# Last attention of a four-batch transformer stack: the first head's scores from the projected halves, ahead of the values, and its rows of maxima ahead of the second pair's loads

**Trace summary.** The page is one execution under the profiler, slowest core; times in us unless marked ns, Lnnn a source line. Parts: engine busy times, 40 slices in busy tenths (PEclk is TensorE's granted clock), DMA queues, the critical chain, the costliest instruction groups (busy, mean ns, idle before and its releaser), DMA issues.

```text
span 4116.2 us, 54578 instructions
## 1 busy us (share of the span) xinstructions
PE 3507.9 (85%) x21230; PEld 1928.5 (47%) x21230; DVE 2197.6 (53%) x5106; ACT 1534.0 (37%) x2374; POOL 273.6 (7%) x227
## 2 busy tenths in 40 slices
PE   7787887887797589998889898898988989889899
PEld 5333333433332378886445344463344543444534
DVE  7664664673664346665643535635447255374343
ACT  5344243334334234443542223523324332254322
POOL 0000010001001134443000000000000000000000
PEclk9899899898898789999999999998999999999989
DMA  7402300410320487775111302113021021201130
GB/s 280 106 10 71 109 10 18 155 16 7 129 52 2 76 261 217 227 230 153 22 27 27 68 1 63 27 26 67 2 53 35 2 42 53 47 17 27 27 68 11
DMA packets 201960, 292.35 MB, mean 71 GB/s; under 512 B 92844, under 2 KB 159038, under 8 KB 184960
## 3 DMA queue, kind: packets, MB, share of 16 engines
q1 hardware_dynamic: 184677, 268.27, 24.6%
q0 software_dynamic: 17024, 20.53, 2.5%
HBM read 210.06 MB, written 77.23 MB: 70 GB/s over the span
## 4 chain that ended last, share of the span: by engine, by line
PE 58%; DVE 22%; ACT 7%; DMA 6%; issue 4%; SPq 1%; POOL 1%; another core or an unknown queue 0%; ACTq 0%; DVEq 0%; POOLq 0%
PE ps L877 7%; DVE max_parts L2058 5%; PE ps L827 5%; PE ps L1398 5%; PE ps L829 5%; PE ps L828 5%; PE ps L1015 3%; PE ps L1244 3%; PE ps L1251 3%; PE ps L975 3%; PE ps L1137 2%; PE ps L998 2%; DMA q_stack<-in_exp_W 2%; PE ps L1172 2%; ACT arena L1509 2%
## 5 line engine op out<-in xcount | busy, mean ns | idle before, releaser
L877 PE MATMUL ps<-ternary_W,ident 128*128 128x512 f16 x2260 | 681.0, 417 | 132.2 <-ACT arena L1636 39.5
L2058 DVE TENSOR_REDUCE max_parts<-ps 128x1 f32<-128x512 f32 (+3 forms) x768 | 384.2, 550 | 202.5 <-PE ps L978 123.2
L1509 ACT ACTIVATE arena<-ps 128x256 f32<-128x256 f32 (+7 forms) x512 | 318.6, 650 | 451.3 <-PE ps L998 249.2
L877 PEld LDWEIGHTS ps<-ternary_W,ident 128*128 128x128 f16 x2260 | 227.2, 105 | 452.7 <-issue 151.9
L1978 DVE CAST arena<-arena 128x256 f16<-128x256 f32 (+3 forms) x424 | 159.3, 376 | 254.1 <-ACT arena L1673 135.2
L1575 ACT ACTIVATE arena<-ps 77x1024 f32<-77x1024 f32 x192 | 190.4, 1016 | 194.3 <-PE ps L1164 191.5
L975 PE MATMUL ps<-k_stack,q_stack 96*128 96x512 f16 (+3 forms) x576 | 196.0, 377 | 69.8 <-DVE max_parts L2058 33.8
L2494 DVE TENSOR_REDUCE max_parts<-ps 128x1 f32<-128x512 f32 x256 | 169.7, 688 | 160.6 <-PE ps L1371 158.1
L1738 ACT ACTIVATE arena<-ps 128x1024 f32<-128x1024 f32 x128 | 130.5, 1023 | 332.9 <-PE ps L1387 332.9
L1980 DVE TENSOR_TENSOR arena<-arena 128x256 f16<-128x256 f32 (+3 forms) x424 | 245.9, 580 | 14.7
L1398 PE MATMUL ps<-arena 128*96 128x512 f32 x512 | 246.1, 592 | 1.7 <-ACT arena L1738 1.7
(11 more groups left out here) (442 smaller groups left out, 7302.9 us busy)
## 6 DMA issues: line engine op xcount, KB each, us to landing
arena<-scr_expert_weights SPq DMA_DIRECT2D x52, 1024.0 KB
k_stack<-scr_expert_weights SPq DMA_DIRECT2D x26, 1024.0 KB
q_stack<-in_exp_W SPq DMA_DIRECT2D x16, 1024.0 KB
scr_expert_weights<-k_stack SPq DMA_DIRECT2D x16, 1024.0 KB, 4.9
q_stack<-scr_q SPq DMA_DIRECT2D x108, 128.0 KB, 3.8
scr_q<-arena SPq DMA_DIRECT2D x48, 256.0 KB, 2.3
k_stack<-scr_q SPq DMA_DIRECT2D x72, 128.0 KB, 4.7
scr_q<-arena SPq DMA_DIRECT2D x16, 512.0 KB, 4.3
```

The lines of the kernel that those rows point to most:

```text
L877: pe.matmul(s[:, 0:CH], ident[:], Wq1[:, 0, 0:CH], start=True, stop=True)
L1509: act.activation(PR[:, n % NP, kt * P:T], slot(L, "ST", g, kt, j)[:, kt * P:T], ACT.Exp).then_inc(*did("act", L, "exp", g, kt, j))
L2058: dve.tensor_reduce(mpart[:, j * NT + t, c:c + 1], slot(L, "S", g, t, j, c)[:, 0:n], AX, ALU.max).then_inc(*frees("dve", L, "S", g, t, j, c))
```

**Timings so far.**

- median of 3: 4128.05 us (4118.94 to 4129.86)
- profiled execution: 4118.32 us, span 4116.2 us
- mean granted TensorE clock: 0.931 of full speed
- busy in the span: TensorE 3507.9 us (85%), VectorE 2197.6 us (53%), ScalarE 1534.0 us (37%)
- first and last transpose of maxima: 2335.7 and 4063.7 us, 16 in all: 4 heads in 4 batches

**Reference program.**

```python
def _L3_ffn_ref(x, Wq, bq, Wk, bk, Wv, bv, Wr, br, Wo, bo):
    N_HEAD, N_ACTIVE, D_MODEL, D_ATTN = (16, 4, 256, 64)
    dist = softmax(mean(x @ Wr + br, axis=1), axis=-1)
    top_vals, top_idx = top_k(dist, K)
    ...
    Q, Kt, V = (proj(Wq, bq), proj(Wk, bk), proj(Wv, bv))
    Qk = take_along_axis(Q, idx, axis=1) * g    # and Kk, Vk in the same way
    scores = einsum('bksd,bktd->bkst', Qk, Kk) / sqrt(64)
    attn = softmax(scores, axis=-1)
    out = einsum('bkst,bktd->bksd', attn, Vk)
    return out.transpose(0, 2, 1, 3).reshape(B, S, K * dh) @ Wo + bo
```

**Modification.** The first head's scores are taken from the halves in SBUF (`qhl`, `khl`; high times high, high times low, low times high) and no longer from the stacks. The value tiles, of the same eight matmuls each, become steps of the attention: the scores come first, then two value tiles, the transpose of the maxima, and the other six. The waits for the stacks move to the turned scores. Sixteen fill matmuls go. SyncE sends the first head's maxima after it has written the second pair's halves and before it loads the second pair's stacks.

```diff
-    steps = [("S", 0, t, c) for t in range(NT) for c in range(2)] + [("MT", 0)]
+    steps = [("S", 0, t, c) for t in range(NT) for c in range(2)]
+    steps += [("V", 0), ("V", 1), ("MT", 0)] + [("V", t) for t in range(2, NT)]
...
                 for m in range(KD):
                     spill("F3", m)
+                    if m:
+                        max_rows("F3", 0)
                     for n, (dst, src) in enumerate([(QS[0:DS, 0], d_q[0]), (QS[DS:P, 0], d_q[1]), (KS[0:DS, 0], d_k[0]),
                                                     (KS[DS:P, 0], d_k[0]), (QS[0:DS, 1], d_q[0]), (KS[0:DS, 1], d_k[1])]):
...
-                max_rows("F3", 0)
...
-                pe.wait_ge(*of("dve", "F", "bv_lo"))
-                for t in range(NT):
-                    s = claim("S", "F3", "v", t)
...
-                pe.wait_ge(*of("ld_const", 4))
                 for step in last_attention_steps():
                     if kind == "S":
                         if t == 0 and c == 0:
-                            pe.wait_ge(*of(f"ld_stack{h // 2}", "F3", 5))
+                            pe.wait_ge(*(of(f"ld_stack{h // 2}", "F3", 5) if h else of("dve", "F3", "klo", 0)))
                         s = claim("S" if h else "SB", "F3", "S", h, t, c)
+                        if h == 0:
+                            for a, b_ in ((0, 0), (0, 1), (1, 0)):
+                                mm = pe.matmul(s[:], qhl[0:DS, a, 0, t * P:(t + 1) * P], khl[0:DS, b_, 0, c * CH:(c + 1) * CH], start=a + b_ == 0, stop=a == 1)
+                            mm.then_inc(*did("pe", "F3", "S", h, t, c))
+                            continue
...
+                    elif kind == "V":
+                        t = step[1]
+                        s = claim("S", "F3", "v", t)
+                        pe.wait_ge(*of("dve", "F", "bv_lo"))
...
                     elif kind == "MT":
                         s = claim("S", "F3", "MT", h)
-                        busy(s, 0 if h else 6)
...
                     elif kind == "ST":
                         if kt == 0:
-                            busy(s, 0 if h else 10)
+                            pe.wait_ge(*of("ld_const", 4))
+                            pe.wait_ge(*of(f"ld_stack{h // 2}", "F3", 5))
                             pe.wait_ge(*of(f"ld_m{h % 2}", "F3", h, 1))
```

More of the change, by code:

```diff
@@ L1372, in _ @@
                                   start=False, stop=True).then_inc(*did("pe", "F3", "S", h, t, c))
+                    elif kind == "V":
+                        t = step[1]
+                        s = claim("S", "F3", "v", t)
+                        pe.wait_ge(*of("dve", "F", "bv_lo"))
+                        for k in range(KD):
+                            split3(s[:, 0:D], parts(XT, k, slice(t * P, (t + 1) * P)), (Wsel[:, 2, 0, k, :], Wsel[:, 2, 1, k, :]), k == 0, False)
+                        pe.matmul(s[:, 0:D], ident[0:1, 0:1].to_broadcast([1, P]), bvh[:, 0, :], start=False, stop=False)
+                        pe.matmul(s[:, 0:D], ident[0:1, 0:1].to_broadcast([1, P]), bvh[:, 1, :], start=False, stop=True).then_inc(*did("pe", "F3", "v", t))
                     elif kind == "MT":
                         s = claim("S", "F3", "MT", h)
-                        busy(s, 0 if h else 6)
                         pe.wait_ge(*of("dve", "F3", "negm", h))
@@ L1724, in _ @@
                 act.wait_ge(*of("dve", "F3", "ones"))
[L1725 to L1730, removed]
                 n = 0
                 for step in last_attention_steps():
-                    if step[0] == "ST":
+                    if step[0] == "V":
+                        t = step[1]
+                        act.wait_ge(*of("pe", "F3", "v", t))
+                        act.activation(VP4[:, t, :, 0:DS], slot("F3", "v", t)[:, 0:D].rearrange("p (h d) -> p h d", d=DS), ACT.Copy,
+                                       scale=1.0 / WS).then_inc(*did("act", "F3", "vp", t))
+                        released(("F3", "v", t), "act", ("F3", "vp", t))
+                    elif step[0] == "ST":
                         _, h, kt = step
```

**Predicted.** It took a chain of waits in each batch (halves, trip into the stacks, sixteen reductions, maxima) as the bound, not one engine. Turned scores 2.7 us earlier per batch, 10.8 us over four, gave 4117 us, from 4106 to 4129.

**After the run.** Run time went up by 0.82%.

The changed kernel takes 4157.79 us (median, 4145.12 to 4173.98) against 4125.7 us before (4114.25 to 4131.52): the ratio is 1.0082, 95% interval 1.0065 to 1.0100, so it is slower by 0.8%. The profiled execution took 4163.9 us, span 4161.8 us, mean granted clock 0.921 (0.931 before).

What follows compares the result with a forecast made beforehand.

Steps and rivals of the forecast that it cites:

- the turned scores at about 2336.5 us instead of 2339.16: First head, each batch: six value tiles of 1.08 us after the transpose end the wait; 2.7 us earlier, 10.8 over four.
- The way to the other side: TensorE's clock falls waiting before the reductions; score and value tiles at half speed, 4 us per batch, 4144 us; chance 0.11.
- The fill matmuls that the change removes were called free: After the transpose, six value tiles of 1.08 us each replace fill matmuls that were said to cost nothing.
- The second pair's loads go out later, but head 2 needs them only later still: Stack loads of the second pair go out some 4 us later; head 2 needs them only tens of us later.
- The third matmul of a score tile stays hidden, because four banks are filled ahead: First head's scores: three 64-row matmuls replace two, about 0.65 us per tile, hidden behind VectorE's reductions.

**Why the prediction was wrong.**

It forecast 4117 us (4106 to 4129); the kernel took 4157.8 us against 4125.7 us before.

- **Main cause.** TensorE now fills four banks with the first head's scores and then stands still for 3.35 us until VectorE's first reduction. Its granted clock falls from 1.00 to 0.50 at the end of this wait, and the 64-row score matmuls behind it don't lift it, and the value tiles do so only late in the third and fourth batch: it stays low for about 27 to 34 us in each of the four batches. Summed over the four batches, the time from the end of the last projected half to the first turned score grew from 89.26 to 125.96 us. Both halves of the cause are shown. With sixteen 128-row fill matmuls ahead of the scores, which take the place of the wait, this sum was 72.87 us, the clock stayed at 1.00 and the kernel took 4107.8 us, 50.0 us less; with the wait kept and the same score matmuls over 128 rows in place of 64, the clock was low for 3.4 us only and the kernel took 4110.8 us.
- **The step that failed: the turned scores at about 2336.5 us instead of 2339.16, 2.7 us earlier in each batch.** It failed by its condition, that the granted clock stays at 1.00, and not by its arithmetic. The sum put 18.2 us between the last half and the turned scores, with score matmuls 0.22 us apart and value tiles of 1.08 us, as they are at full clock. With the wait filled it measured 18.21 us in the first batch; in the changed kernel it was 31.84, 32.09, 30.22 and 31.81 us, because score matmuls took 0.425 us, so that the third one of each tile was no longer hidden behind the reductions, and value tiles 1.92 us.
- **The way to the other side was named, but sized at half and held to be unlikely.** The prediction said that the clock might fall where TensorE waits with filled banks, and that score and value tiles would then run at half speed. It gave this a price of 4 us per batch, 4144 us in all, and a slower kernel a chance of 0.11. The loss was (4157.8 - 4125.7) / 4 = 8.0 us per batch. Against the same order at full clock, with the wait filled, it was (125.96 - 72.87) / 4 = 13.3 us per batch; the prediction had a loss of 4 us there in place of a gain of 2.7, which makes 6.7. The 4 us had no working, and it was not asked what would bring the clock back.
- **The fill matmuls that the change removes were called free.** They took little time (six of them 1.47 us ahead of the transpose in the chain before), but they are 128 rows tall. With the scores alone taken from the halves in the kernel before, and the fill kept, the clock of the second batch stayed at 0.50 through 20.6 us of 64-row scores and rose in the fill behind them. The change took the fill away together with the 128- and 96-row scores; up to the turned scores it left 64-row scores and value tiles, which have 256 columns and two one-row matmuls each. No run kept the old fill in the new order.
- **One batch was read for four.** The clock of 1.00 over the value tiles was that of the first and third batch. In the second it was 0.50 for 8.6 us, and from the last half to the turned scores the second and fourth batch took 23.74 us each, against 20.83 in the first. That a clock can fall there after a wait of only 1.66 us among the value tiles was in the trace of before, and would have raised the chance of the other side; the same wait stands in all four batches and the clock fell in two, and why in these two stays open. It also means that the gain at full clock is larger than forecast: 89.26 - 72.87 = 16.4 us over the four batches from last half to turned scores, where the prediction had 10.8; 10.5 us of it are the shorter path (4 x 2.62) and the rest is mostly the low clock of two batches, now gone. The median with the wait filled, 4107.8 us, is 14.6 us under that of the kernel before taken with it (4122.4 us).
- **The second pair's loads go out later, but head 2 needs them only later still.** Right as far as the runs show, and the new place of the maxima is worth next to nothing: put back behind the loads, with the wait filled, the kernel took 4105.2 us against 4107.8 us.
- **The third matmul of a score tile stays hidden, because four banks are filled ahead.** Right at full clock: sixteen reductions took 9.66 us, as before. The same four banks are why TensorE ran out of work ahead of them.

The Trainium skill, "TensorE: Matmul & The Clock Gate", Part 1, says that "the default state is throttled, and activity releases the throttle". The fall at a wait of 3.35 us agrees with it. The same Part of the Trainium skill has two states, 1.2 and 2.4 GHz, and here too the stretches inside one state read 0.50 or 1.00. On the rise the measurement decides: TensorE was busy for 14.00 of 14.00 us with 64-row matmuls at 0.50 and was not released, while with 128-row matmuls of the same columns the clock was back after 3.4 us.

**What to carry to other kernels.**

When work is moved ahead of a slower engine, look for the wait that TensorE gets where its banks are full, and at what follows it. With 128-row scores behind it, a wait of 3.4 us cost about 1 us per batch (19.3 to 19.7 us from reductions to turned scores against 18.3 us with the wait filled); with 64-row scores it cost 13.3 us per batch. Splitting a contraction into shorter pieces is then not neutral, even if the profile shows TensorE hidden there, and neither may be the removal of fill matmuls. Fill such a wait: sixteen 128-row matmuls did it here, and fewer or shorter ones were not run. Read the granted clock of every repetition of a stage, since in one trace it may be 1.00 in one batch and 0.50 in the next.

**What the runs showed of the hardware.**

- A stretch in which TensorE is busy with hardly a gap can stay at the low clock: 30 us of 64-row, 512-column matmuls and 128-row, 256-column value tiles (each with two one-row matmuls) in the first batch of the changed kernel, and 8.6 us of value tiles alone in the second batch before. The 64-row scores did not lift the clock in any of the four batches. Value tiles did in the third and fourth, after some 12 and 15 us of them; they did not in the first and second, in 16 us. What makes the difference stays open.
- The same matmuls hold the high clock if they start in it: scores of 64 rows and value tiles ran 18 us at 1.00 in all four batches once the wait ahead of them was filled. So here the matmuls that kept the clock high could not be relied on to bring it back.
- Where the clock falls in some batches and not in others, the time spreads. With the scores' source alone changed, runs lay between 4118.56 us (mean granted clock 0.937) and 4175.27 us (0.920), and in the one profiled two batches of four were low; with the wait filled, they lay between 4103.02 and 4108.99 us.
